# Weight preparation and the second tokens' normalisation re-ordered ahead of an attention loop

## The edit

- VectorE works on the first two hidden tiles before it scales the keys, not after; the value scaling, its sums and the last row move to behind the second normalisation and into the second chunk.
- TensorE and ScalarE take the fold of the query weights one tile later; the transposes of the second chunk's normalised tokens go behind the first half of the down products, no longer in front of it.
- The loads are re-ordered (the down weights ahead of the second half of qn, the second half of x behind kvd), the row of gains and scales comes as 128 rows over SP's queue and not by a broadcast over ScalarE's. ScalarE's Silu table is loaded by a small activation at the start.
- The down weights come as six full tiles, the last 64 rows twice, so scaling and splitting them is one instruction each.
- The low halves of the rotary query weights are all GpSimd's; before, VectorE had half of them. In the attention loop the low half of key tile 7 goes from VectorE to GpSimd (DVE_LOWS), except in the last two groups.

```diff
 KEYS, LAST = 4, 8
-DVE_LOWS = (3, 7)
+DVE_LOWS = (3,)
 LATE_DVE = (1, 3, 5, 7)
...
         with ExitStack() as c:
+            with ExitStack() as d:
+                uvb = sbuf(d, "uvb", [P, NH, LAT])
             dn_raw = sbuf(c, "dn_raw", [P, MT, HID])
...
             bsum = sbuf(c, "bsum", [P, NH])
-
-            with ExitStack() as d:
-                uvb = sbuf(d, "uvb", [P, NH, LAT])
             fold_sb = sbuf(c, "fold_sb", [P, 2, 2, HID])
...
                     sp.dma_start(gu_raw[:, :, c0:c1], gu_in[:, :, c0:c1]).then_inc(ld.gu[i], 16)
+                sp.dma_start(rows[:, :], rows_in).then_inc(ld.rows, 16)
                 sp.dma_start(kvu[:, :, :, :], kvu_in).then_inc(ld.kvu, 16)
...
                     sp.dma_start(qn_raw[:, heads, :], qn_in[:, heads, :]).then_inc(ld.qn[q], 16)
-                sp.dma_start(x[:, CT:, :], x_dram[:, CT:, :]).then_inc(ld.x[2], 16)
-                sp.dma_start(dn_raw[:, 0:FULL, :], dn_in[0:FULL * P, :].rearrange("(j p) o -> p j o", p=P)
-                             ).then_inc(ld.dn, 16)
-                sp.dma_start(dn_raw[0:TAIL, FULL, :], dn_in[FULL * P:INTER, :]).then_inc(ld.dn, 16)
+                    if q == 0:
+                        sp.dma_start(dn_raw[:, :, :], dn_in).then_inc(ld.dn, 16)
                 sp.dma_start(qp_raw[:, :, :, :], qp_in).then_inc(ld.qp, 16)
                 sp.dma_start(kvd_raw[:, :, :], kvd_in).then_inc(ld.kvd, 16)
+                sp.dma_start(x[:, CT:, :], x_dram[:, CT:, :]).then_inc(ld.x[2], 16)
                 sp.dma_start(cs[:, :, :, :], rope_in[:, 0:CT, :, :]).then_inc(ld.cs, 16)
...
                 for j in range(MT):
-                    if j == 2:
+                    if j == MT - 1:
                         norm_root(pool, 2)
-                        norm_root(pool, 3)
                     ffn_hidden_low(pool, 0, j)
+                norm_root(pool, 3)
                 pool.wait_ge(pr.kvd_hi, 1)
...
                                         ).then_inc(pr.kvd_lo, 1)
+                pool.wait_ge(pr.qp_hi, 1)
+                for k in range(KH):
+                    nc.gpsimd.tensor_tensor(wq_lo[:, k, :, LAT:P], qp_raw[:, k, :, :], f32(wq_hi[:, k, :, LAT:P]),
+                                            ALU.subtract).then_inc(pr.qp_lo_g, 1)
                 norm_root(pool, KEYS)
...
-                pool.wait_ge(pr.qp_hi, 1)
-                nc.gpsimd.tensor_tensor(wq_lo[:, 0, :, LAT:P], qp_raw[:, 0, :, :], f32(wq_hi[:, 0, :, LAT:P]),
-                                        ALU.subtract).then_inc(pr.qp_lo_g, 1)
                 def rotate(n):
...
                 act.dma_start(scales[:, :, :], scales_in).then_inc(ld.scale, 16)
-                act.dma_start(rows[:, :], rows_in.partition_broadcast(P)).then_inc(ld.rows, 16)
+                act.wait_ge(pr.consts, 1)
+                nc.scalar.activation(exp_ready[:, :], raise_p[:, :], ACT.Silu)
...
                         ffn_gate(act, 0, j)
-                    if j == 2:
-                        act.wait_ge(pr.bsum, 1)
-                        fold_copy(act, 0)
                     if j >= 1:
                         ffn_hidden_high(act, 0, j - 1)
-                    if 2 <= j < 1 + N_FOLD:
-                        fold_copy(act, j - 1)
-                    if 2 <= j < 2 + N_FOLD:
-                        query_weights_high(act, j - 2)
+                    if j == 3:
+                        fold_copy(act, 0)
+                    if 3 <= j < 2 + N_FOLD:
+                        fold_copy(act, j - 2)
                     if j == 3:
                         act.wait_ge(pr.dn, 1)
-                        nc.scalar.activation(dn_hi[:, 0:FULL, :], dn_raw[:, 0:FULL, :], ACT.Copy)
-                        nc.scalar.activation(dn_hi[0:TAIL, FULL, :], dn_raw[0:TAIL, FULL, :], ACT.Copy).then_inc(pr.dn_hi, 1)
-                norm_high(act, 2)
-                norm_high(act, 3)
+                        nc.scalar.activation(dn_hi[:, :, :], dn_raw[:, :, :], ACT.Copy).then_inc(pr.dn_hi, 1)
+                    if 3 <= j < 3 + N_FOLD:
+                        query_weights_high(act, j - 3)
                 act.wait_ge(ld.kvd, 16)
...
                 nc.scalar.activation(wq_hi[:, :, :, LAT:P], qp_raw[:, :, :, :], ACT.Copy).then_inc(pr.qp_hi, 1)
+                norm_high(act, 2)
+                norm_high(act, 3)
                 def latent_queries(n):
...
                     if j == 2:
-                        act.wait_ge(pr.qp_lo_g, 1)
-                        act.wait_ge(pr.qp_lo_v, 1)
+                        act.wait_ge(pr.qp_lo_g, KH)
                         norm_high(act, KEYS)
...
-                def sum_values():
+                def value_terms():
                     nc.vector.tensor_tensor(uvb[:, :, :], kvu[:, :, 1, :], b_bc.unsqueeze(1).to_broadcast([P, NH, LAT]),
                                             ALU.mult).then_inc(pr.uvb, 1)
+
+                def sum_values():
                     dve.wait_ge(pr.uvb, 1)
...
                                             ).then_inc(pr.vsub, 1)
+
+                def value_row():
                     dve.wait_ge(pr.vsub, 1)
                     dve.wait_ge(pr.bsum, 1)
-                    nc.vector.tensor_copy(vup[:, :, ONE], bsum[:, :]).then_inc(pr.vrow, 1)
+                    nc.vector.tensor_copy(kvu[:, :, 1, ONE], bsum[:, :]).then_inc(pr.vrow, 1)
...
                     dve.wait_ge(pr.half, 1)
-                    dve.wait_ge(ld.dn, 32)
-                    nc.vector.tensor_tensor(dn_raw[:, 0:FULL, :], dn_raw[:, 0:FULL, :],
-                                            ds_bc.unsqueeze(1).to_broadcast([P, FULL, HID]), ALU.mult)
-                    nc.vector.tensor_tensor(dn_raw[0:TAIL, FULL, :], dn_raw[0:TAIL, FULL, :], ds_bc[0:TAIL, :], ALU.mult
-                                            ).then_inc(pr.dn, 1)
+                    dve.wait_ge(ld.dn, 16)
+                    nc.vector.tensor_tensor(dn_raw[:, :, :], dn_raw[:, :, :],
+                                            ds_bc.unsqueeze(1).to_broadcast([P, MT, HID]), ALU.mult).then_inc(pr.dn, 1)
+
+                def down_low():
+                    dve.wait_ge(pr.dn_hi, 1)
+                    nc.vector.tensor_tensor(dn_lo[:, :, :], dn_raw[:, :, :], f32(dn_hi[:, :, :]), ALU.subtract
+                                            ).then_inc(pr.dn_lo, 1)
...
-                scale_keys()
                 for j in range(MT):
                     ffn_hidden(dve, 0, j)
-                    if j == 0:
+                    if j == 1:
+                        scale_keys()
                         fold_keys()
-                        sum_values()
-                    if j == 1:
-                        dve.wait_ge(ld.x[2], 16)
-                        norm_stats(dve, 2)
-                        norm_stats(dve, 3)
                     if j == 2:
                         scale_down()
-                    if 2 <= j < 4:
-                        query_weights_low(dve, j - 2)
                     if j == 3:
-                        dve.wait_ge(pr.dn_hi, 1)
-                        nc.vector.tensor_tensor(dn_lo[:, 0:FULL, :], dn_raw[:, 0:FULL, :], f32(dn_hi[:, 0:FULL, :]),
-                                                ALU.subtract)
-                        nc.vector.tensor_tensor(dn_lo[0:TAIL, FULL, :], dn_raw[0:TAIL, FULL, :],
-                                                f32(dn_hi[0:TAIL, FULL, :]), ALU.subtract).then_inc(pr.dn_lo, 1)
+                        down_low()
+                        query_weights_low(dve, 0)
                     if j == 4:
-                        norm_apply(dve, 2)
-                    if j >= 4:
-                        query_weights_low(dve, j - 2)
-                    if j == 4:
-                        norm_apply(dve, 3)
+                        query_weights_low(dve, 1)
+                dve.wait_ge(ld.x[2], 16)
+                norm_stats(dve, 2)
+                query_weights_low(dve, 2)
+                norm_stats(dve, 3)
+                norm_apply(dve, 2)
+                query_weights_low(dve, 3)
+                norm_apply(dve, 3)
+                value_terms()
                 norm_low(dve, 2)
+                sum_values()
                 norm_low(dve, 3)
-                scale_values()
                 ffn_residual(dve, 0, 0)
-                fold_values()
                 ffn_residual(dve, 0, 1)
...
                     ffn_hidden(dve, 1, j)
-                    if j == 0:
-                        dve.wait_ge(pr.qp_hi, 1)
-                        nc.vector.tensor_tensor(wq_lo[:, 1, :, LAT:P], qp_raw[:, 1, :, :], f32(wq_hi[:, 1, :, LAT:P]),
-                                                ALU.subtract).then_inc(pr.qp_lo_v, 1)
+                    if j == 1:
+                        scale_values()
                     if j == 2:
+                        fold_values()
+                        value_row()
                         latent_stats(dve, 0)
...
                         context_out(n - 2)
-                    probabilities(n - 1, 7)
```

(30 more changed lines are left out.)

## What the kernel has to compute

```python
# x (4, 1024, 256); 16 heads, DQK 128, DPE 64, DV 128, LAT 64, INTER 704
def _L0_attn_ref(hidden_states, q_w, kv_down_w, ln_g, ln_b, kv_up_w, out_w):
    q = jnp.einsum('bsh,oh->bso', hidden_states, q_w).reshape(b, s, NH, QHD)
    q_nope, q_pe = (q[..., :DQK], q[..., DQK:])
    kvc = jnp.einsum('bsh,oh->bso', hidden_states, kv_down_w)
    kv_lat, k_pe = (kvc[..., :LAT], kvc[..., LAT:])
    kv_ln = (kv_lat - mu) * jax.lax.rsqrt(var + LN_EPS) * ln_g + ln_b
    kv = jnp.einsum('bsl,ol->bso', kv_ln, kv_up_w).reshape(b, s, NH, DQK + DV)
    k_nope, v = (kv[..., :DQK], kv[..., DQK:])
    ...
    scores = jnp.einsum('bqhd,bkhd->bhqk', query, key) * scale
    probs = jax.nn.softmax(scores, axis=-1)
    ctx = jnp.einsum('bhqk,bkhd->bqhd', probs, v).reshape(b, s, NH * DV)
    return jnp.einsum('bsc,oc->bso', ctx, out_w)

def _L0_ffn_ref(x, gate_w, up_w, down_w, gate_s, up_s, down_s):
    g = jnp.einsum('th,ih->ti', xf, gate_w) * gate_s
    u = jnp.einsum('th,ih->ti', xf, up_w) * up_s
    hdn = jax.nn.silu(g) * u
    out = jnp.einsum('ti,hi->th', hdn, down_w) * down_s
...
x = x + 0.5 * _L0_ffn_ref(_layernorm(x, axis=-1), ...)
x = x + _L0_attn_ref(_layernorm(x, axis=-1), ...)
x = x + 0.5 * _L0_ffn_ref(_layernorm(x, axis=-1), ...)
```

## The kernel as it stood

| | before |
|---|---|
| median of 3 runs | 354.27 us (352.82 to 358.49) |
| the profiled execution | 353.62 us, span 351.7 us |
| busy over the span | PE 326.9, DVE 274.4, ACT 230.6, POOL 204.2 us |
| TensorE clock granted, mean | 0.974 |
| busy from 16 to 32 us | PE 12.80, DVE 14.26, ACT 6.44, POOL 7.30 us |
| busy from 32 to 44 us | PE 11.01, DVE 9.41, ACT 8.16, POOL 5.85 us |
| busy from 54 to 60 us | PE 3.04, DVE 6.00, ACT 1.21, POOL 5.10 us |
| busy from 66 to 110 us | PE 39.82, DVE 34.61, ACT 19.20, POOL 25.50 us |

### Its profile

The page is one execution under the profiler, slowest core; times in us unless marked ns, Lnnn a source line. Parts: engine busy times, 40 slices in busy tenths (PEclk is TensorE's granted clock), DMA queues, the critical chain, the costliest instruction groups (busy, mean ns, idle before and its releaser), DMA issues.

```text
span 351.7 us, 5649 instructions; the slowest of 8 cores (347.4 to 351.7 us)
## 1 busy us (share of the span) xinstructions
PE 326.9 (93%) x1860; PEld 258.3 (73%) x1860; DVE 274.4 (78%) x439; ACT 230.6 (66%) x423; POOL 204.2 (58%) x192
## 2 busy tenths in 40 slices
PE   5869896999969999999999999999998999889996
PEld 5747685888737777877877877877677777668986
DVE  3397979468896989889899899899999886755632
ACT  2616632252448888878879879879877798766432
POOL 3326417366547887766676776766766675433513
PEclk9869999899989999999999999999999999999999
DMA  5999100000000000000000000000000000000000
GB/s 112 311 333 339 57 2 0 3 15 1 2 1 0 2 0 1 2 0 2 15 2 2 0 1 2 3 0 0 2 1 1 2 0 0 3 0 2 0 32 31
DMA packets 5340, 11.30 MB, mean 32 GB/s; under 512 B 640, under 2 KB 4288, under 8 KB 4672
## 3 DMA queue, kind: packets, MB, share of 16 engines
q1 hardware_dynamic: 4608, 10.36, 9.2%
q10 hardware_dynamic: 704, 0.60, 0.9%
HBM read 10.36 MB, written 0.52 MB: 31 GB/s over the span
## 4 chain that ended last, share of the span: by engine, by line
PE 69%; DVE 12%; issue 6%; POOL 5%; DMA 4%; ACT 2%; SPq 1%; DVEq 0%; POOLq 0%; ACTq 0%
PE s_pair L1570 19%; PE pre_bank L1520 8%; PE pair L1587 6%; PE pair L1497 6%; PE pair L579 4%; PE pair L1599 4%; DMA kvu<-in_kvu 4%; PE pre_bank L579 3%; PE bank L1633 2%; POOL odd_lows L833 2%; PE pre_bank L668 2%; PE bank L595 2%; PE s_pair L668 2%; DVE xn L449 2%; DVE mx L1315 2%
## 5 line engine op out<-in xcount | busy, mean ns | idle before, releaser
L1067 ACT ACTIVATE prob<-s_pair,raise_p 128x512 f32<-128x512 f32 x128 | 87.8, 686 | 34.1 <-PE s_pair L1570 28.8
L833 POOL TENSOR_TENSOR odd_lows<-prob,p_hi 128x512 f16<-128x512 f32 x46 | 62.7, 1376 | 33.8 <-ACT p_hi L1079 30.2
L833 POOL TENSOR_TENSOR even_lows<-prob,p_hi 128x512 f16<-128x512 f32 x46 | 62.0, 1361 | 33.2 <-ACT p_hi L1079 28.8
L1315 DVE TENSOR_REDUCE mx<-pre_bank 128x1 f32<-128x1024 f32 x58 | 70.8, 1220 | 12.7 <-PE pre_bank L1520 12.1
L1079 ACT ACTIVATE p_hi<-prob 128x512 fp32r<-128x512 f32 x120 | 75.3, 628 | 0.0
L1570 PE MATMUL s_pair<-q_hi,kst_lo 128*128 128x512 f32 x128 | 51.8, 405 | 0.4 <-issue 0.3
L1570 PE MATMUL s_pair<-q_hi,kst_hi 128*128 128x512 f32 x128 | 50.2, 392 | 0.0
L1570 PE MATMUL s_pair<-q_lo,kst_hi 128*128 128x512 f32 x128 | 50.0, 391 | 0.0
L1520 PE MATMUL pre_bank<-kst_hi,q_hi 128*128 128x512 f32 x116 | 38.5, 413 | 3.4 <-DVE mx L1315 3.2
L1587 PE MATMUL pair<-p_hi,vst 128*128 128x512 f32 x128 | 40.2, 395 | 1.0 <-DVE p_hi L1349 1.0
L1520 PEld LDWEIGHTS pre_bank<-kst_hi,q_hi 128*128 128x128 f32 x116 | 20.0, 190 | 15.2 <-issue 8.0
(11 more groups left out here) (243 smaller groups left out, 805.0 us busy)
## 6 DMA issues: line engine op xcount, KB each, us to landing
qn_raw<-in_qn SPq DMA_DIRECT2D x2, 1024.0 KB, 15.2
ow_raw<-in_ow SPq DMA_DIRECT2D x1, 2048.0 KB, 16.3
kvu<-in_kvu SPq DMA_DIRECT2D x1, 1024.0 KB, 13.5
qp_raw<-in_qp SPq DMA_DIRECT2D x1, 1024.0 KB, 11.4
dn_raw<-in_dn SPq DMA_DIRECT2D x1, 640.0 KB, 16.8
gu_raw<-in_gu SPq DMA_DIRECT2D x2, 256.0 KB, 7.9
gu_raw<-in_gu SPq DMA_DIRECT2D x1, 512.0 KB, 10.5
x<-in_x SPq DMA_DIRECT2D x1, 512.0 KB, 16.9
```

The source lines that it names most:

```text
L833: vec.tensor_tensor(p_lo[n % 2][:, kt, :], prob[:, kt % PROB_BUFS, :], f32(p_hi[:, kt % SPLIT_BUFS, :]), ALU.subtract).then_inc(done, 1)
L1067: nc.scalar.activation(prob[:, kt % PROB_BUFS, :], S_BANK[kt % 2], ACT.Exp, bias=raise_p[:, :], scale=SCALE).then_inc(at.e, 1)
L1315: nc.vector.reduce_max(mx[n % 2][:, b:b + 1], maxima_bank(n, b), AX).then_inc(at.mx, 1)
```

## Expected

Ahead of the loop TensorE sets the pace but starves on VectorE, which becomes the limit: 8 of 12 us counted, plus 0 to 1 us in the loop. Likeliest 345.8 us, 8 in 10 between 342.0 and 350.5.

## On the chip

Faster: a run takes 3.3% less time than it did.

| | before | changed |
|---|---|---|
| median | 353.34 us (5 runs) | 341.55 us (5 runs) |
| ratio to before | | 0.9667, interval 0.9644 to 0.9689 |
| span of the slowest core | 351.7 us | 339.7 us |
| busy, PE / DVE / ACT / POOL | 326.9 / 274.4 / 230.6 / 204.2 us | 322.5 / 255.3 / 229.0 / 227.1 us |
| first exponential of the loop, mean of 8 cores | 104.16 us | 95.35 us |

The change saves 11.8 us, 3.3%. The spans of the slowest cores say where: 10.0 us ahead of the loop, 1.9 to 2.0 us in it, nothing behind it. In the mean of the eight cores the loop begins 8.8 us earlier; the time is that of the slowest core.

A forecast was written before the change was run, and what follows sets the result against it.

The forecast's parts named there:

- The discount for a full VectorE: Ahead of the loop: VectorE, its work mostly moved and not removed, becomes the limit, so 8 of 12 us count.
- The start, 5 us: First hidden tile: two hidden tiles first and Silu's table early remove TensorE's 3.2 us wait and most slow matmuls, 5 us.
- The second chunk, 3 us of wait and 2.5 us of slow matmuls: Keys' normalisation: VectorE's 1.22 us low half goes to GpSimd, worth 3 us of wait and about 2.5 us of slow matmuls.
- The second normalisation, 1.5 us: Down products: the second normalisation no longer stands in front of them, so one of its waits, some 1.5 us, goes.
- The loop, 0 to 1 us: Attention loop, row maxima waits 3.2 us in all: VectorE gives GpSimd one low half of each group, worth 0 to 1 us.
- The slow matmuls behind a wait: Ahead of the loop: matmuls after a TensorE wait run slow, six 512-column ones taking 2.90 us against 1.39 us later.

## Looking back

### Why the prediction was wrong

The time fell from 353.3 to 341.55 us, by 11.8 us. Three parts of the change, each put back alone, account for it: the start as before cost 5.3 us (346.82 against 341.54 us on one chip), the low halves of the rotary weights as before 5.1 us (346.67 us), and the low half of key tile 7 back on VectorE 2.0 us of the attention loop (213.55 against 211.55 us from first to last exponential). The three add to 12.4 us. Parts put back one at a time need not add up, but it leaves little for the rest of the change (the later folds, the order of the second normalisation, the moved value scaling, the other loads, the six full down tiles), none of which was run by itself. The prediction gave 345.8 us and a range that ended at 342.0. It named the right places, counted 12 us ahead of the loop, and then took 4 us off again. That step was wrong: 10.0 us came where it counted 8. The second miss is the loop, 2.0 us where it gave 0 to 1. These two make about 3.5 of the 4.2 us between 345.8 and 341.55; the rest is that it reckoned from 354.27 us, and the kernel before measured 353.34.

**The discount for a full VectorE.** The prediction argued that VectorE, busy 14.26 of 16 us early on and 6.00 of 6.00 us from 54 to 60, would become the limit, so that 8 of 12 us came through. Ahead of the loop 10.0 us came through on the slowest cores (8.8 us in the mean of the cores). The figure was read as work, and half of the second one was not: from 54 to 60 us four normalising instructions had taken 4.38 us because GpSimd was subtracting at the same time, first over 128x1024 (3.41 us), then over 128x512 (1.31 us); with GpSimd idle they take 1.38 us. The change moved GpSimd's larger subtraction to an earlier time, the four now end before the smaller one begins, and so 3.0 us of busy time left VectorE without an instruction removed. A trial shows it as a cause: with only one of GpSimd's two subtractions put back at its old time, the four took 4.50 us again and the kernel 4.2 us more. The early stretch was inflated in the same way, in a smaller part: a product over 128x1024 took 2.30 us there beside a GpSimd subtraction, and 1.21 us in the changed kernel. In the changed kernel VectorE is busy 11.20 of the early 16 us and 17.98 of the second chunk's 21.8 us, and TensorE all of both. The Trainium skill, "SBUF — State Buffer", section "Who interferes with whom", says that tensor_scalar is one of the VectorE instructions that can take the pair of ports shared with GpSimd, and that whoever issues first holds the pair for the whole instruction while the other blocks fully. The trace agrees: the four are of this kind, the first took 2.46 us and ended 0.16 us behind GpSimd's subtraction, the second 1.35 us and ended 0.16 us behind GpSimd's next one, and the other two took 0.40 us each. The idea behind the discount was not empty, though. With 2.4 us of needless work added to VectorE in the second chunk, the loop began 1.9 us later in the mean (from one profiled execution), so what is added there is paid in good part. The change did add there, the value scaling with 3.6 us of instructions, but it took out 1.22 us of VectorE's own low half and the 3.0 us of waiting.

**The start, 5 us.** The size held, 5.3 us. The mechanism held in part: the prediction laid the wait to key weights that land at 17.46 us and are scaled ahead of the first hidden tile, and to the Silu table, and took the late landing as given. That order put back alone cost 2.1 us, for with the new loads the key weights are there by 15.3 to 16.2 us. The row of gains loaded by a broadcast over ScalarE's queue, put back alone, cost 2.9 us: on some cores, other ones each time, the first gate weights then came some 3.5 to 4.6 us late (first split at 11.32 us against 6.69 on the same core). With both put back and the table load late, the slowest core again had its key weights only at 17.59 us and TensorE a wait of 3.3 us for the hidden tile, and its span was 345.2 us; the cores with late gate weights took 342.2 to 342.4. So order and loads act together, and the prediction gave the loads no term. The table load was not put back by itself; on that core it was over 3.4 us before VectorE came to the hidden tile.

**The second chunk, 3 us of wait and 2.5 us of slow matmuls.** Size right, 5.1 us; the cause only in part. The prediction named VectorE's own low half of 1.22 us. That half put back alone, with GpSimd's kept early, cost 2.5 us. GpSimd's half alone, put back at its old time with nothing added to VectorE, cost 4.2 us and stretched the four normalising instructions from 1.38 to 4.50 us. Both together cost 5.1 us, less than the 6.7 of the two, and GpSimd's half alone is already 4.2 of it: the overlap is the larger part.

**The second normalisation, 1.5 us.** A misread row. TensorE's wait for normalised tokens, 5.3 us in three times from 0 to 66 us, was taken to hold a wait in front of the down products. It held 2.0 and 0.3 us at 8 to 9 us, where x has only just landed, and the 3.0 us of the second chunk. From 32 to 44 us TensorE had waited 1.0 us in all, for another tile, and 0.5 us is left now.

**The loop, 0 to 1 us.** It gave 2.0 us. The prediction looked at the wait for row maxima over the whole loop, 3.2 us, which barely changed (3.0 us). The wait that went was another one: TensorE waited 1.1 us, once, at 287 us, for VectorE's low half of tile 7 itself. It is there on all eight cores of the kernel before and with the low half put back alone, and on none of the changed kernel. Some 0.2 us less of waiting for row maxima and 0.4 us gained bit by bit over the first ten groups make up the rest on the one core that was followed through the loop, 1.7 us there.

**The slow matmuls behind a wait.** This step held. Six 512-column matmuls took 2.90 us behind the first stall (at 20.5 us) and 2.40 us behind the second (at 60.6 us), at a granted clock of 0.50 from 20 to 26 us, the lower level of 1.2 GHz, and of 0.72 from 60 to 66 us, where it rose again on the way. In the changed kernel neither wait of TensorE is there, and the same groups take 1.36 to 1.38 us at a granted clock of 1.00, 2.4 GHz. With either stall restored the slow group was back: 2.90 us, and 2.56 us. The Trainium skill, "TensorE: Matmul & The Clock Gate", section "Part 1: The HAM clock gate", says that TensorE is granted 1.2 of its 2.4 GHz when it has been idle; the trace agrees, with 0.50 behind the wait of 3.2 us.

### What to carry to other kernels

Before an engine is called full, compare its instructions with the same instructions elsewhere in the trace: four that take 4.4 us in one place and 1.4 in another are waiting, and a change on the other engine can free that time. Read a row of summed waits by its single times and starts before giving it a place in the sum. And where the metric is the slowest of eight cores, read the start on all of them: a late load that strikes other cores in each run is paid every time.

### What the runs showed of the hardware

- VectorE's normalising instructions (SBUF to SBUF, 128x256, four of them) took 1.38 us alone, and 4.37 to 4.50 us beside two GpSimd subtractions over SBUF: one of them lasted until the first subtraction ended, the next until the second did. GpSimd paid too: its 128x1024 subtraction took 3.41 us when a VectorE subtraction of 1.22 us began with it, and 2.40 us without.
- With a load by partition broadcast, 192 KB on ScalarE's queue, the first gate weights were split at 10.4 to 11.5 us on two or three of the eight cores, in each of three kernels; with the load issued behind the gate weights as 128 full rows, at 6.2 to 7.9 us on every core. Whether the broadcast or the place in the order does it was not separated.
- A wait of TensorE of 3.0 us, restored by the rotary part alone, cost 5.1 us: the matmuls behind it ran slow, six of them in 2.56 us instead of 1.37, at a mean granted clock of 0.64 from 55 to 61 us.
